# The four attention passes of a fused transformer layer written without a loop, with running semaphore counts

## What was changed

`settle` is gone, and with it every drain and every taking off of counts, at the end of each pass and of the start stage alike (GpSimd keeps one drain, ahead of the passes). The counts go on rising to the end of the program, and each wait names the count since its start. The two loop turns become two more copies of the pass, written by a Python loop, and `b` is then a constant: addresses that were worked out in registers are constants too. ScalarE's counts of `av_done` start from the units of all earlier passes.

```diff
...
     def count(self, sem):
         return self.seen.get(sem.name, (sem, 0))[1]
-
-    def settle(self):
-
-        self.eng.drain()
-        for sem, n in self.seen.values():
-            self.eng.sem_inc(sem, -n)
-        self.seen = {}
...
# the same in the programs of SyncE, GpSimd, ScalarE, VectorE and TensorE (here TensorE's):
             for job in (("QK", RT - 1), ("T", RT - 2), ("T", RT - 1)):
                 evacuated(*job)
-            n.settle()
             pe.wait_ge(w_cut, 2)
...
             evacuated("V", EARLY_V - 1)
-            n.settle()
...
                 if nxt:
                     evacuated("V", EARLY_V - 1)
-                n.settle()
-
-            body(0, False, True)
-            with pe.Fori(1, B - 1) as b:
-                body(b, True, True)
+
+            for b in range(B - 1):
+                body(b, b > 0, True)
             body(B - 1, True, False)
 
 
             for k in range(NRING):
 
 
-                pe.wait_ge(bank_free[k], 1)
+                pe.wait_ge(bank_free[k], n.count(bank_free[k]) + 1)
...
# GpSimd, ahead of the passes:
             nc.gpsimd.memset(wlook[:, :], 0.0)
-            n.settle()
+            pool.drain()
...
# ScalarE:
-                lead = NPROBS if carry else 0
+                lead = NG * NU * b
...
                     if lead + u >= NPROBS:
                         act.wait_ge(av_done, lead + u - NPROBS + 1)
-                        n(av_done)
                     act.wait_ge(sc_ready, n(sc_ready))
```

More of the change, by code:

```diff
@@ L506, in body @@
                                      x_flat[bass.ds(r0 + (t + 2) * P, P), :]).then_inc(xres_in[t % 2], 16)
-                n.settle()
-            n.settle()
-            body(0, False, True)
-            with sp.Fori(1, B - 1) as b:
-                body(b, True, True)
+            for b in range(B - 1):
+                body(b, b > 0, True)
             body(B - 1, True, False)
@@ L590, in body @@
                         step += 1
-                n.settle()
-            body(0, False, True)
-            with pool.Fori(1, B - 1) as b:
-                body(b, True, True)
+            for b in range(B - 1):
+                body(b, b > 0, True)
             pool.drain().then_inc(lut_done, 1)
```

## The program it belongs to

```python
x = x + attn(layernorm(x), w_qkv, b_qkv, q_ln_w, k_ln_w, w_out, b_out)
    # q, k = rmsnorm(q), rmsnorm(k); softmax(causal(q k^T / sqrt(16))) v; @ w_out + b_out
h = layernorm(x)
x = x + (silu(h @ lut[gate_idx].T) * (h @ lut[up_idx].T)) @ lut[down_idx].T   # inner size 688
```

## Where the time went without the edit

| | us |
|---|---|
| time, median of 3 (lowest, highest) | 903.5 (903.3, 906.9) |
| the profiled execution, its time | 904.6 |
| its span in the profile | 902.8 |
| PE busy | 743.0 (82%) |
| DVE busy | 728.4 (81%) |
| ACT busy | 525.8 (58%) |
| POOL busy | 244.5 (27%) |

### Profiler output for the unedited kernel

One profiled execution on the slowest core, in us unless ns is written; L12 is line 12 of the kernel. 1 busy time (PEld: TensorE's weight loads), 2 busy tenths in 40 slices (PEclk: granted clock), 3 DMA queues, 4 the chain that ended last, 5 costly groups with the idle time before them and its releaser, 6 DMA issues.

```text
span 902.8 us, 20157 instructions
## 1 busy us (share of the span) xinstructions
PE 743.0 (82%) x7341; PEld 474.0 (53%) x7366; DVE 728.4 (81%) x2188; ACT 525.8 (58%) x1059; POOL 244.5 (27%) x237
## 2 busy tenths in 40 slices
PE   0644588887888888786898878898889899999998
PEld 0421345443455544344554434553446788888887
DVE  8536789999988899995999999789973676666675
ACT  1451168887866888774688877689896111211111
POOL 7220044544434544532444454200000000000000
PEclk9965589999999999998999999999999999999999
DMA  6023300002340001324000123400002011111100
GB/s 199 24 71 105 84 2 25 25 26 78 89 130 14 25 25 49 81 80 117 13 25 25 40 75 85 124 15 2 2 21 65 24 36 48 48 47 47 48 24 24
DMA packets 53011, 47.03 MB, mean 52 GB/s; under 512 B 7494, under 2 KB 46249, under 8 KB 52908
## 3 DMA queue, kind: packets, MB, share of 16 engines
q1 hardware_dynamic: 51196, 43.57, 16.7%
q10 hardware_dynamic: 1712, 2.11, 0.7%
HBM read 28.61 MB, written 16.78 MB: 50 GB/s over the span
## 4 chain that ended last, share of the span: by engine, by line
PE 40%; DVE 38%; ACT 14%; issue 5%; ACTq 1%; PEld 0%; DMA 0%; DVEq 0%; POOL 0%; PEldq 0%; SPq 0%; POOLq 0%
DVE maxj L858 11%; DVE mfull L862 9%; ACT probs L728 9%; PE sc L1265 9%; PE mx L1139 5%; PE ov L1351 5%; PE mx L1408 5%; DVE picked L1058 4%; PE sc L1191 3%; PE mx L1164 3%; PE mx L1265 2%; PE sc L1186 2%; DVE parts L843 2%; DVE xnT L970 1%; ACT qkraw L622 1%
## 5 line engine op out<-in xcount | busy, mean ns | idle before, releaser
L728 ACT ACTIVATE probs<-sc,escale 128x512 f32<-128x512 f32 (+1 forms) x640 | 379.0, 649 | 84.7 <-PE sc L1191 71.8
L589 POOL TENSOR_TENSOR wlook<-wlook,picked 128x484 f32 (+1 forms) x144 | 177.8, 1241 | 264.6 <-DVE picked L1058 264.3
L858 DVE CUSTOM_DVE_ANT_0 maxj<-mx,causal 128x128 bf16<-128x128 f32 (+3 forms) x512 | 219.1, 485 | 22.3 <-PE mx L1164 22.0
L862 DVE TENSOR_REDUCE mfull<-mx 128x1 f32<-128x512 f32 x256 | 162.4, 681 | 31.4 <-PE mx L1164 31.2
L1351 PE MATMUL ov<-probs,vaug 128*32 128x256 f32 (+1 forms) x2560 | 158.7, 366 | 0.0
L1164 PE MATMUL mx<-ks,qs 48*128 48x512 f16 (+3 forms) x768 | 116.9, 341 | 44.3 <-DVE mfull L862 22.2
L1191 PE MATMUL sc<-qs,ks 50*128 50x256 f16 (+1 forms) x1280 | 119.2, 265 | 27.9 <-ACT probs L728 27.1
L1351 PEld LDWEIGHTS ov<-probs,vaug 128*32 128x32 f32 x2560 | 66.9, 109 | 68.4 <-issue 40.4
L551 POOL TENSOR_TENSOR rstd<-var,minus_half 128x4 f32<-128x4 f32 (+1 forms) x12 | 16.4, 1365 | 299.2 <-DVE var L800 299.2
L681 ACT ACTIVATE probs<-sc 128x512 f32<-128x512 f32 x40 | 23.9, 598 | 122.2 <-PE sc L1265 88.0
L1191 PEld LDWEIGHTS sc<-qs,ks 50*128 50x128 f16 x1280 | 47.5, 95 | 83.6 <-ACT probs L728 66.8
(11 more groups left out here) (146 smaller groups left out, 1312.5 us busy)
## 6 DMA issues: line engine op xcount, KB each, us to landing
parts_scratch<-parts SPq DMA_DIRECT2D x16, 512.0 KB, 3.2
qs<-parts_scratch SPq DMA_DIRECT2D x96, 64.0 KB, 2.2
ks<-parts_scratch SPq DMA_DIRECT2D x96, 64.0 KB, 2.2
xin<-in_L_attn_x_dram SPq DMA_DIRECT2D x4, 1024.0 KB, 6.9
xres<-in_L_attn_x_dram SPq DMA_DIRECT2D x32, 128.0 KB, 2.1
x_scratch<-x2t SPq DMA_DIRECT2D x32, 128.0 KB, 1.7
xin<-x_scratch SPq DMA_DIRECT2D x8, 512.0 KB, 4.0
out_dram<-x2t SPq DMA_DIRECT2D x32, 128.0 KB, 1.8
```

The lines of the kernel that those rows point to most:

```text
L589: nc.gpsimd.tensor_tensor(w, w, picked[:, step % 2, 0:LW], ALU.add).then_inc(picked_free, 1)
L728: nc.scalar.activation(probs[:, u % NPROBS, par * HP:(par + 1) * HP, 0:w], sc_bank(u, par)[:, :, 0:w], ACT.Exp, scale=escale[:, 0:1]).then ...
L858: last = nc.vector.tensor_tensor_reduce(out=maxj[:, k, col:col + w], in0=src, in1=causal[:, BANK - w:], scale=1.0, scalar=LEAST, op0=ALU.a ...
L862: last = nc.vector.reduce_max(mfull[:, at], src, AX_X)
```

## Measured

| | before | after |
|---|---|---|
| time, median (lowest, highest), us | 903.4 (902.4, 906.9), 4 runs | 892.6 (892.4, 893.8), 4 runs |
| the profiled execution, its time, us | 904.6 | 892.4 |
| its span, us | 902.8 | 890.6 |
| mean granted TensorE clock | 0.957 | 0.961 |

A forecast was written before the change was run, and what follows sets the result against it. Inside a pass DVE and PE were taken to share the limit, unchanged; only boundary work goes. From 903.5 us, minus 13 for pauses, minus 1.5 for the clock, plus 1 for the first boundary, gives 890 us, between 884 and 897.

The forecast's parts named there:

- PE's pauses lie on the path: At the pass boundaries: PE's pauses hold up the kernel, because DVE then waits for PE's row maxima, 7.91 us at the back edge.
- There are four boundaries to win at: At the four boundaries, PE stands still for 1.58, 2.34, 7.70 and 2.64 us, together 14.3 us.
- Each pause is won in full but for 0.3 us: At each of the four boundaries about 0.3 us stays as the ordinary gap between units, so 13 us is won.
- The first boundary brings little, about 0.3 us: At the first boundary DVE still has queued maxima, so perhaps half of PE's 1.58 us is won; about 1 us taken off.
- The clock gives 1.5 us back for good: Behind the longest pause the clock is at 0.50 for 3 us; this costs about 1.5 us and should not recur.
- The jump makes PE fetch code, and this waits behind the transfers: At the back edge PE's pause takes 7.7 us because code is fetched behind transfers 76% busy, at 228 GB/s.
- Straight code is fetched ahead of need: At the pass boundaries of the changed kernel, straight code is fetched early, unlike code after a jump; no separate size given.
- the danger of 912 us: Straight code waits behind the bursts, 7.7 us at each of three later boundaries; near 912 us; slower by over 0.5%: 0.04.

## Review

### Why the prediction of 890 us held, and where its steps missed

The main cause of the gain is the back edge of the hardware loop, the jump from the end of one pass to the start of the next. In the kernel before PE, DVE and ACT all stand still there, PE for 7.70 us. With the passes written out and the counts still taken off, that pause was 2.37 us, like those at the other boundaries (2.25 and 2.24), and this alone won 6.4 us around the start of pass 2, of the 7.2 us that the full change won there and of the 12.2 us between the two spans. By the whole time, the written-out passes alone gave 0.9935 of the kernel before and the full change 0.9862 beside the same kernel, so by this measure the loop is about half of the gain (by the medians, 9.4 of 13.5 us, it is more), and the drains and counts are the rest.

The prediction said 890 us, between 884 and 897; the median was 892.6 us. The gains by stretch below are leads: by how much ScalarE's copies of the weighted sums come earlier than in the kernel before.

- **PE's pauses lie on the path. Right, with a limit that it did not see.** The prediction read the path from DVE's wait of 7.91 us for PE's maxima. With TensorE's program alone left as before, nothing is won (907.2 us, ratio 1.0014). But with TensorE's program alone changed, half of the gain is missing (899.5 us, 0.9928): DVE then shows a pause of 5.51 us of its own at the back edge, and PE waits for it. A row says who came last, not who would have come just before.
- **There are four boundaries to win at. Wrong count.** There is a fifth, behind pass 3. PE stood there for 2.06 us on its own taking off of counts before the feed-forward part, and for 0.79 us after. That, with a clock at 0.73 behind it which was 1.00 after, is most of the 2.8 us won in this part, for which the sum had nothing.
- **Each pause is won in full but for 0.3 us. Too much at the starts of passes 1 to 3.** For pass 1 about 2.0 us was expected and 1.4 us came: DVE lost its 2.06 us pause and then waited 0.45 us for x, whose load starts at the same boundary (6.37 us of transfer on the chain of work there). For pass 2 the pause and the clock behind it stood in the sum with 8.9 us and 7.2 us came. PE's pause itself was won in full (its first scores led by 3.39 us before and by 11.16 us behind the boundary), but DVE then waited 1.12 us for x. For pass 3 about 2.3 us was expected and 1.1 us came, as DVE's wait of 2.48 us became one of 1.40 us for GpSimd's last table step.
- **The first boundary brings little, about 0.3 us. Wrong.** The sum took 1 us off the 1.3 us there, where the half that its text speaks of would be 0.6 us. The start brought 2.0 us. The first maxima began at 73.14 us instead of 74.12, after a PE pause of 2.47 us instead of 3.51; the taking off of counts in the start stage was not in the sum at all. The other 1 us came at the boundary itself.
- **The clock gives 1.5 us back for good. About right where the pause was, and lost again elsewhere.** The 3 us at 0.50 behind the long pause are gone. With the passes written out and the counts still taken off, PE led by 6.11 us at the first scores of pass 2 and by 7.46 us at scores 7 us later, so about 1.35 us came there. But in the profiled execution of the changed kernel a lowered stretch (0.72 and 0.60) came up at 519 to 529 us, in the middle of a pass, and took 2.3 us of lead. In another execution of the same kernel it was not there, and a smaller one lay at 360 to 380 us and took 1.2 us. Both begin 110 us behind the first scores of their pass, where PE has little work in every pass (busy for 2.48 of 4 us just before the fall at 521 us), so in the sum they are a cost that can come in any pass, and not one that the long pause alone makes. The Trainium skill, "TensorE: Matmul & The Clock Gate", "What's actually happening", calls half rate the default state, which activity releases; the long pause agrees (0.81 over it, 0.50 behind it). Why the clock falls at that place in one pass and not in another stays open: PE was busy for 2.72 of 4 us before the fall at 368 us, and for 2.75 of 4 us at the same place where the clock stayed at 1.00.
- **The jump makes PE fetch code, and this waits behind the transfers. The first right, the second mostly wrong.** The trace records transfers of code, 16 KB each, in a queue of TensorE's own: with TensorE's program alone straight there was none during the pause, and with TensorE's program alone looping there were two. In all four traces in which PE jumps back, one of them ends 1.4 to 1.5 us before PE goes on. But with an eighth of x loaded, PE's pause was 6.24 us, and with the transfers that stack keys and queries moved away as well (24% busy, 70 GB/s) it was 6.43 us. There the same kernel's first boundary, without a jump, took 2.39 us. So the jump back costs 4.0 us by itself, and the burst adds 1.3 us in the kernel before. The Trainium skill, "Advanced Engine Details and Errata", "Control Flow Timing", gives a branch about 51 ns and a compare-and-branch about 108 ns; the 4.0 us measured here for a back edge over a whole pass is far more. The same page, "ISA Cache", states cache lines of 16 KB or 256 instructions and 128 KB for TensorE, which as an estimate from that page is 2,048 instructions; pass 1 has 1,534 matrix multiplies and 1,546 weight loads on PE, so by this the start of the pass would be gone at the jump. The trace agrees: 12 packets and 0.20 MB of TensorE's code came in during pass 1, from 263 to 414 us. No run takes the fetch alone away, so that all of the 4.0 us go to it is read from these times and not shown by an experiment.
- **Straight code is fetched ahead of need. Right.** This was what the danger of 912 us hung on. In the changed kernel PE was busy for 7.54 of 8 us with the transfer engines at 96% and 261 GB/s, and a packet of its code came in just then, from 412.0 to 413.4 us.

The terms of the sum against what the leads showed, in us: start 0.3 and 2.0; start of pass 1 2.0 and 1.4; back edge 7.4 and its clock 1.5 against 7.2; clock in pass 2 nothing against a loss of 2.3; start of pass 3 2.3 and 1.1; end of pass 3 nothing and 2.8. They add up to 13.5 and 12.2. The total was close because misses of both signs cancelled, which is luck.

### What to carry to other kernels

Look for the same pause at every turn of a long loop body: an engine idle on "issue" at the first instruction of the body, longer than at a boundary without a jump, with a packet of the kind "instruction" that ends just before the engine goes on. It is won only if every engine that takes part loses it, so measure engine by engine what would stand next in line. And when a pause goes, the loads that were issued inside it come too late by what was saved: moving them ahead in the same change is worth a try, which no run here made.

### What the runs showed that was not expected

- A boundary with a jump back over a whole pass stops an engine for several microseconds: PE for 6.43 us even with only 70 GB/s of transfers, DVE for 5.51 us with PE's program straight (at 241 GB/s). A drain and the taking off of counts alone cost PE 2.0 to 2.4 us each time.
- In the kernels where ACT loops, the end of the first turn (before the jump) also shows ACT idle for 2.96 to 3.07 us ahead of its last exponentials, 2.98 us in the kernel before, where the kernels with ACT's passes written out have 1.64 us. In each of the four traces with the longer idle time a packet of 8 KB of code comes in during it (413.1 to 413.6 us in the kernel before) and ACT goes on 1.2 to 1.4 us after its end; with ACT's passes written out there is none at that place. So this looks like the same wait for code, one step ahead of the jump. It is not shown to be a gain: with the passes written out and the counts still taken off, the lead of ACT's last copy of pass 1 rose by 1.3 us, but PE's last work before the boundary kept its lead of 0.78 us.
- The granted clock can fall in the middle of a pass, with no pause of over 1 us near it. It did so behind a stretch in which PE was busy for 2.48 of 4 us, and PE then ran at half clock (0.51) from 521 to 528 us. In the other execution it fell behind 2.72 of 4 us, while 2.75 of 4 us at the same place of another pass was followed by no fall, so in these rows the busy share does not tell the two apart.
